# Graph network kernel: row one-hots made per group, a deeper ring of key one-hots, unread semaphore increments left out

**Profile.** How to read it: one execution, slowest core, us unless ns; L and a number is a source line. 1 busy time by engine, 2 the same in 40 slices (tenths; PEclk the granted TensorE clock), 3 DMA queues, 4 the chain that set the end, 5 groups by cost and what they waited for, 6 DMA issues and landing times. The chain is left out here.

```text
span 9188.0 us, 156507 instructions
## 1 busy us (share of the span) xinstructions
PE 7921.5 (86%) x44932; PEld 5807.5 (63%) x44932; DVE 4519.5 (49%) x13439; ACT 2120.3 (23%) x3391; POOL 6574.7 (72%) x6520
## 2 busy tenths in 40 slices
PE   3899888889867777777757999999999999999999
PEld 2444455555555555555546787777777778877778
DVE  7765544444422222222226555555555555555553
ACT  3222223333332222222212111111111111111112
POOL 3777776676657777777763777777777777777773
PEclk9999999999977878788877888988888897888789
DMA  4223233333335455555533111111111111111112
GB/s 159 73 87 103 91 106 116 115 116 115 116 120 148 133 135 135 134 134 133 136 84 104 55 56 55 55 55 55 55 55 55 54 55 55 56 55 55 55 56 85
DMA packets 655563, 830.52 MB, mean 90 GB/s; under 512 B 403023, under 2 KB 453920, under 8 KB 649424
## 3 DMA queue, kind: packets, MB, share of 16 engines
q0 software_dynamic: 202080, 414.26, 15.8%
q10 hardware_dynamic: 151834, 300.84, 10.2%
q1 hardware_dynamic: 301526, 114.06, 4.9%
HBM read 620.97 MB, written 207.61 MB: 90 GB/s over the span
## 5 line engine op out<-in xcount | busy, mean ns | idle before, releaser
L712 POOL DMA_INDIRECT arena<-up_tab,edge_i x3125 | 3148.6, 1008 | 974.7 <-issue 946.3
L712 POOL DMA_INDIRECT rows<-h_tab,idx x1590 | 1716.3, 1079 | 656.5 <-issue 460.3
L1567 PEld LDWEIGHTS psum<-onehot,arena 128*128 128x128 f32 x12500 | 1636.6, 208 | 446.2 <-DVE arena L1646 261.8
L712 POOL DMA_INDIRECT rows<-o_tab,idx x1590 | 1518.6, 955 | 491.2 <-issue 470.7
L1567 PE MATMUL psum<-onehot,arena 128*128 128x64 f32 x12500 | 1618.9, 289 | 157.8 <-DVE arena L1613 157.1
L717 PE MATMUL psum<-hot,rows 128*128 128x64 f32 x6380 | 988.2, 311 | 706.4 <-DMA rows<-o_tab,idx 299.5
L717 PEld LDWEIGHTS psum<-hot,rows 128*128 128x128 f32 x6380 | 921.1, 224 | 819.2 <-issue 805.8
L1557 PE MATMUL psum<-M,work 128*128 128x256 f32 (+1 forms) x3750 | 1065.5, 432 | 0.0
L1633 DVE TENSOR_TENSOR arena<-arena,dirs 128x480 f32<-128x480 f32 x625 | 422.7, 676 | 1246.7 <-DMA arena<-up_tab,edge_i 1246.4
L1557 PEld LDWEIGHTS psum<-M,work 128*128 128x128 f32 x3750 | 811.3, 231 | 309.3 <-issue 194.9
L1352 PE MATMUL psum<-arena 128*128 128x384 bf16 x4100 | 943.0, 390 | 7.7 <-DMA arena<-count_tab 7.7
(11 more groups left out here) (226 smaller groups left out, 8029.1 us busy)
## 6 DMA issues: line engine op xcount, KB each, us to landing
count_tab<-arena ACTq DMA_DIRECT2D x41, 3200.0 KB
arena<-count_tab ACTq DMA_DIRECT2D x410, 320.0 KB
arena<-up_tab,edge_i POOLq DMA_INDIRECT x3125
rows<-h_tab,idx POOLq DMA_INDIRECT x1590
rows<-o_tab,idx POOLq DMA_INDIRECT x1590
root_tab<-slot_c SPq DMA_DIRECT2D x50, 256.0 KB, 2.1
arena<-root_tab SPq DMA_DIRECT2D x50, 256.0 KB, 2.8
emb_tab<-turned ACTq DMA_DIRECT2D x125, 100.0 KB
```

What stands on the lines that cost most here:

```text
L712: pool.indirect_dma_start(out=to[:, D * t:D * (t + 1)], out_offset=None, in_=tab, in_offset=bass.IndirectOffsetOnAxis(ap=nodes[:, t:t + 1] ...
L1567: last = nc.tensor.matmul(sums[q % 2][:, W * half:W * (half + 1)], msgs[:, q % S, MP * t + D * half:MP * t + D * (half + 1)], onehot[:, q ...
```

**Timings so far.**

| what | value |
|---|---|
| time, median of 3 runs (range) | 9187.75 us (9184.19 to 9201.55) |
| profiled execution: time, span | 9189.79 us, 9188.0 us |
| PE (TensorE matmul) busy | 7921.5 us, 86% |
| PEld (weight load) busy | 5807.5 us, 63% |
| POOL (GpSimd) busy | 6574.7 us, 72% |
| DVE (VectorE) busy | 4519.5 us, 49% |
| ACT (ScalarE) busy | 2120.3 us, 23% |
| dense counting on TensorE, first and last start (L1049) | 233.4 and 2508.6 us |

**Computes.**

```python
h = relu(layernorm(x))
msg = h[src]
agg = segment_sum(msg, dst, num_segments=num_nodes)
deg = segment_sum(ones_like(dst), dst, num_segments=num_nodes)
agg = agg / maximum(deg, 1.0)[:, None]
out = agg @ W1_l + h @ W1_r + b1
...   # the second hop does the same with W2_l, W2_r, b2; then the message pass
```

**Modification.** For each counted group VectorE now makes the row one-hots of all its tiles in one tensor_tensor comparison (step-zero operand: the rows, now stored as 16-bit numbers in a table of their own) instead of one tensor_scalar per tile. Key one-hots are still made tile by tile, in a ring of six instead of four; the row one-hots lie in a ring of three groups. The increments of dve_waited and pe_waited, which nothing waits for, are left out in the first pass, and most of them in the second. Two small tiles of a later step move into spare space of an existing one.

```diff
-KR = 4
+KR = 6
+GR = 3
...
-    key_tab = table("key_tab", [P, 2, DT])
+    key_tab, row_tab = table("key_tab", [P, DT]), table("row_tab", [P, DT], F16)
...
-                then(vec.tensor_copy(rel_c[:, DT:2 * DT], a))
+                then(vec.tensor_copy(row_half, a))
...
-            sp.dma_start(keys[:, :, 0:n], key_tab[:, :, ds(c, n)]).then_inc(keys_in, 16)
+            sp.dma_start(keys[:, 0:n], key_tab[:, ds(c, n)]).then_inc(keys_in, 16)
+            sp.dma_start(key_rows[:, 0:n], row_tab[:, ds(c, n)]).then_inc(keys_in, 16)
...
             def make(gi):
-                for t in range(part.tiles):
-                    k = gi * part.tiles + t
+                k = gi * part.tiles
+                if gi >= GR:
+                    dve.wait_ge(tile_used, c + (k - (GR - 1) * part.tiles))
+                elif begun(b) and gi == 0:
+                    dve.wait_ge(tile_used, c)
+                n = part.tiles
+                nc.vector.tensor_tensor(row_hot[:, gi % GR, 0:n, :], spread(iota_k[:, 0:P].rearrange("p (a j) -> p a j", a=1), [P, n, P]),
+                                        spread(key_rows[:, k:k + n].rearrange("p (t a) -> p t a", a=1), [P, n, P]), ALU.is_equal)
+                for t in range(n):
+                    k = gi * n + t
                     if k >= KR:
                         dve.wait_ge(tile_used, c + (k - KR + 1))
-                    elif begun(b) and k == 0:
-                        dve.wait_ge(tile_used, c)
-                    if k == 0:
-                        dve.sem_inc(dve_waited, 1)
-                    nc.vector.tensor_scalar(row_hot[:, k % KR, :], iota_k[:, 0:P], keys[:, 1, k:k + 1], None, ALU.is_equal)
-                    nc.vector.tensor_scalar(key_hot[:, k % KR, 0:H * part.width], iota_k[:, 0:H * part.width], keys[:, 0, k:k + 1],
+                    nc.vector.tensor_scalar(key_hot[:, k % KR, 0:H * part.width], iota_k[:, 0:H * part.width], keys[:, k:k + 1],
                                             None, ALU.is_equal).then_inc(tile_made, 1)
                 if gi == 0 and begun(b):
                     keep_block(b - 1, p - 1)
...
                     pe.wait_ge(tile_made, c + (k + 1))
-                    pe.sem_inc(pe_waited, 1)
                     for i in range(2):
-                        last = nc.tensor.matmul(to[:, i, 0:half], row_hot[:, k % KR, :], key_hot[:, k % KR, half * i:half * (i + 1)],
+                        last = nc.tensor.matmul(to[:, i, 0:half], row_hot[:, gi % GR, t, :], key_hot[:, k % KR, half * i:half * (i + 1)],
                                                 start=(t == 0), stop=(t == part.tiles - 1))
                     last.then_inc(tile_used, 1)
```

More of the change, by code:

```diff
@@ L188, in program @@
             high = arena[:, 10600:10600 + DT]
+            row_half = wide[6][:, DT:DT + (DT + 1) // 2].bitcast(F16)[:, 0:DT]
             group_first, group_limit, block_first = arena[:, 0:DG], arena[:, 600:600 + DG], arena[:, 1200:1200 + DB]
@@ L266, in _ @@
                     act.wait_ge(tabled, 2)
-                    act.dma_start(key_tab, rel_c[:, 0:2 * DT].rearrange("p (a n) -> p a n", a=2)).then_inc(tables_out, 16)
+                    act.dma_start(key_tab, rel_c[:, 0:DT]).then_inc(tables_out, 16)
+                    act.dma_start(row_tab, row_half).then_inc(tables_out, 16)
                     act.wait_ge(tabled, 3)
                     act.dma_start(late_tab.rearrange("a (p s) -> (a p) s", s=S), late5).then_inc(tables_out, 16)
-                    act.wait_ge(tables_out, 64)
+                    act.wait_ge(tables_out, 80)
                 @block.gpsimd
@@ L741, in tile @@
                 return phase.enter_context(nc.sbuf_tensor(f"{name}_{names[name]}", shape, dt))
-            late_base, late_at = tile("late_base", [P, GROUPS]), tile("late_at", [1, GROUPS], I32)
+            late_base, late_at = arena[:, spare:spare + GROUPS], arena[0:1, spare + 700:spare + 700 + GROUPS].bitcast(I32)
             late_src, late_nodes = tile("late_src", [P, T], I32), tile("late_nodes", [P, T])
@@ L862, in first_pass @@
                 most_tiles, most_keys = max(p.tiles * p.groups for p in PARTS), H * max(p.width for p in PARTS)
-                keys = tile("keys", [P, 2, most_tiles])
-                key_hot, row_hot = tile("key_hot", [P, KR, most_keys], F16), tile("row_hot", [P, KR, P], F16)
+                keys, key_rows = tile("keys", [P, most_tiles]), tile("key_rows", [P, most_tiles], F16)
+                key_hot, row_hot = tile("key_hot", [P, KR, most_keys], F16), tile("row_hot", [P, GR, max(p.tiles for p in PARTS), P], F16)
                 iota_k, iota_b = tile("iota_k", [P, most_keys], F16), tile("iota_b", [P, BW])
@@ L882, in first_pass @@
                     "sums3_made", "merge_made", "merged", "block_added", "block_hots_made", "block_listed")
-                dve_waited, pe_waited, pool_waited, sp_waited, act_waited = sig.some(
-                    "dve_waited", "pe_waited", "pool_waited", "sp_waited", "act_waited")
+                pool_waited, sp_waited, act_waited = sig.some("pool_waited", "sp_waited", "act_waited")
                 table_bank = bank[7]
@@ L974, in body @@
                         def body(part, b, c, g, p, r):
-                            dve.wait_ge(keys_in, b * 16 + 16)
+                            dve.wait_ge(keys_in, b * 32 + 32)
                             def make(gi):
-                                for t in range(part.tiles):
-                                    k = gi * part.tiles + t
+                                k = gi * part.tiles
[8 more added lines that the diff above has]
+                                    k = gi * n + t
                                     if k >= KR:
                                         dve.wait_ge(tile_used, c + (k - KR + 1))
-                                    elif begun(b) and k == 0:
-                                        dve.wait_ge(tile_used, c)
-                                    if k == 0:
-                                        dve.sem_inc(dve_waited, 1)
-                                    nc.vector.tensor_scalar(row_hot[:, k % KR, :], iota_k[:, 0:P], keys[:, 1, k:k + 1], None, ALU.is_equal)
-                                    nc.vector.tensor_scalar(key_hot[:, k % KR, 0:H * part.width], iota_k[:, 0:H * part.width], keys[:, 0, k:k + 1],
+                                    nc.vector.tensor_scalar(key_hot[:, k % KR, 0:H * part.width], iota_k[:, 0:H * part.width], keys[:, k:k + 1],
                                                             None, ALU.is_equal).then_inc(tile_made, 1)
@@ L1170, in second_pass @@
                     "part_used", "sums3_made", "merge_made", "merged", "block_added")
-                dve_waited, pe_waited, pool_waited, sp_waited, act_waited = sig.some(
-                    "dve_waited", "pe_waited", "pool_waited", "sp_waited", "act_waited")
+                pool_waited, sp_waited, act_waited, pe_waited = sig.some("pool_waited", "sp_waited", "act_waited", "pe_waited")
                 vec_in, squared, norm2_made, norm_made, norm_kept, norm_inverted, dirs_made, dirs_stored = sig.some(
```

**Predicted.** Counting in the first pass was taken as paced partly by VectorE, with GpSimd close behind. Grouped comparison +10, deeper ring -30 and missing increments -2 gave -22 us: 9166 us predicted, between 9115 and 9210.

**Outcome.** Change in run time: +2.1%.

The change makes the kernel slower: 9385.18 us (median of 4 runs, 9382.05 to 9390.72) against 9194.65 us (the three runs above and one more), a ratio of 1.0207, 95% interval 1.0189 to 1.0224. That is 190.5 us more.

A forecast was written before the change was run, and what follows sets the result against it.

The forecast's parts named there:

- the missing increments: First pass, counting: leaving out TensorE's increments, one per tile, shortens no row that could be named; 2 us allowed as gain.
- the grouped comparison: First pass, counting: row one-hots cost 282 against 261 us over 1535 tiles, +21 us of VectorE, 10 on the path.
- next limit: First pass, counting: GpSimd, issuing the gathers, stands close behind VectorE; occupied 650.7 us of the 950 us shown, idle 300.4.
- The way to be slower: Counting: 0.46 us per two-tile comparison delays each group's first tile, late rows swallow the ring; about 9225 us; slower 0.18.
- The deeper ring: First pass, counting: six key buffers save at most 63 us of VectorE's waits for room; half taken, 30 us.
- the forecast's road: First pass, counting: VectorE runs two tiles further, 1.1 us, each time the key ring was full, 57 waits.

**Why the prediction was wrong.**

The forecast was 22 us less; measured were 190.5 us more (9385.18 against 9194.65 us).

**The main cause.** GpSimd's gathers of the first pass are held up while VectorE makes the one-hots in the new form. The 1590 gathers took 1953 us of GpSimd in place of 1716, 101 of them over 2.5 us in place of 37, and TensorE waited 341.7 us for gathered rows in place of 160.2. Four runs carry this. With the row one-hots made tile by tile again (their table and ring put back with them, the ring of six and the missing increments kept), the kernel took 9147 us and the gathers 1664 us. With one short wait of VectorE put in behind each group, which takes no work away, the changed kernel fell from 9385 to 9221 us and the gathers to 1704 us. With the old comparison in the new order (a group's rows first, then its keys) it took 9324 us, gathers 1872 us; with the new comparison in the old order (row and key by turns) 9477 us, gathers 2046 us. So both halves of the grouping hurt: key one-hots in a row without a row one-hot of the old form between them, and the comparison with two operands on chip. In the second of these VectorE also advances 0.20 us a row one-hot in place of 0.16, at most 60 us over 1535 tiles, of some 320 us that lie between its ratio to the kernel before, 1.0303, and the 0.9957 of the kernel with rows by tile.

The gathers are not shut out altogether; more of them are held. The table counts, in the traces, the gathers whose first 0.944 us, the time of a median gather, lay wholly in an unbroken run of the dense tiles' one-hots (no idle time of VectorE over 0.02 us), and how many of these lasted over 2.5 us:

| kernel | such gathers | over 2.5 us |
|---|---|---|
| before | 354 | 37 |
| the change | 221 | 100 |
| rows tile by tile again | 386 | 30 |
| the change with a pause per group | 233 | 4 |
| old comparison, rows first, then keys | 279 | 100 |
| new comparison, row and key by turns | 241 | 109 |

**The step that failed** is the one that priced the grouped comparison on VectorE alone. The prediction took it as +21 us of VectorE time, 10 us of it on the path, and treated GpSimd as a next limit of fixed size. VectorE's own time was small as forecast, though of the other sign: the comparison advances it by 0.335 us for two tiles, 0.60 for four and 0.735 for five, together 242 us where the old form took 250. The missing term was the price on another engine: 237 us more of GpSimd's time, and 181.5 us more of TensorE's wait for rows. The trace of the kernel before hinted at it: a gather took 1079 ns on the mean over the first pass but 0.944 us at the median, while the second pass's gathers, with no dense one-hots beside them, took 955 ns. Some 215 us of GpSimd's time in the first pass were already lost to something, and the prediction didn't ask to what.

**The way to be slower** that the prediction named was another one: the comparison delays each group's first tile, with about 9225 us. That delay shows, and near the size named: TensorE's wait for key one-hots grew from 73.1 to 113.9 us. It is the smaller part: with the pause per group, which delays VectorE further (155.3 us of that wait), the time falls.

**What held, and what only came out near.** The deeper ring and the missing increments were priced at 32 us together; with the rows by tile they gain 42 us (9147 against 9189 us, ratio 0.9957, 0.9943 to 0.9971). By the forecast's road, VectorE running further ahead, this is not shown. VectorE's waits ahead of its row one-hots did fall, from 52.2 to 28.1 us, but TensorE's wait for key one-hots stayed (73.1 and 71.5 us). What else fell is the gathers' time, from 1716 to 1664 us, and TensorE's wait for rows, from 160.2 to 142.3 us. That the sizes agree is in part luck. Under the grouped comparison the ring works the other way: back at four, the changed kernel is some 30 us faster (9355 against 9385 us), though the intervals of the two ratios still overlap (1.0160 to 1.0194 and 1.0189 to 1.0224). VectorE's increments alone are worth 12 us at most there (9374 us with them back), no more than the spread of the runs.

**What holds them.** VectorE's form and order decide how long GpSimd takes for the same gathers: 1664 to 2046 us in the runs above. The Trainium skill, "SBUF — State Buffer", section "Who interferes with whom", says that GpSimd shares a read and a write port with VectorE, that a VectorE instruction with two inputs in SBUF contends with a GpSimd instruction that reads SBUF, and that the shared pair is an exclusive lock. The runs fit a contest between the two engines; that it is over a port is shown by no run here. One instruction's length is no bound on the wait: a gather was held for 6.67 us beside 21 VectorE instructions, none of which lasted over 0.68 us. The same section infers that a tensor_tensor takes only the pair's read interface, while the generation of descriptors needs the write interface. With that operation by tile the gathers took 382 us more than with tensor_scalar in the same place (2046 against 1664 us); as a gather also takes its indices from a tile on chip, no run tells which part of it was held.

**What stays open.** What decides whether a gather gets through is not settled: even in the change, 101 of the 221 gathers of the table took at most 1.25 us. Nothing was tried below the level of instructions. No run changed the key one-hots, which stand in every slow stream; from start to start they take 0.26 ns an element ((0.390 - 0.338) us over 200 elements) against 1.04 ns of the new comparison, and how much of the holding is theirs is open. That the four times 9147, 9324, 9385 and 9477 us stand in the order of the gathers' 1664, 1872, 1953 and 2046 us is measured.

**What to carry to other kernels.**

Before VectorE's instructions are regrouped beside gathers that GpSimd issues, compare the gathers' mean with their median: a mean well above it says that some already wait, the timeline beside the long ones shows what VectorE does meanwhile, and a denser or two-operand stream may lengthen the wait. Price such a change on both engines. A short wait of VectorE per group can be worth more than the work that it delays: here 539 of them gave back 164 us of a loss of 190.5 us.

**What the runs showed of the hardware that was not expected.**

With 0.944 us at the median, a single gather lasted up to 7.61 us beside the grouped one-hots and up to 8.73 us beside two-operand comparisons by tile, across 24 and 38 VectorE instructions of at most 0.82 us each. Most such gathers (59 of 101 and 89 of 119) ended 0.85 to 0.95 us after a VectorE copy out of PSUM began. One short pause of VectorE per group brought the longest down to 2.85 us. The comparison of two 16-bit operands, one with step zero, took about 1.04 ns an element between starts of four and five tiles ((0.735 - 0.602) us over 128 elements), with some 0.07 us beside that.
